# First passes of an attention kernel reordered: Q before K before the image prompt, and batch 0's Q copied by ScalarE's queue

**Trace summary.** How to read it: one execution, slowest core, us unless ns; L and a number is a source line. 1 busy time by engine, 2 the same in 40 slices (tenths; PEclk the granted TensorE clock), 3 DMA queues, 4 the chain that set the end, 5 groups by cost and what they waited for, 6 DMA issues and landing times.

```text
span 979.1 us, 25018 instructions
## 1 busy us (share of the span) xinstructions
PE 937.5 (96%) x7178; PEld 900.0 (92%) x7178; DVE 761.5 (78%) x3936; ACT 722.3 (74%) x2538; POOL 546.7 (56%) x520
## 2 busy tenths in 40 slices
PE   5589999999999999999999999999999999999995
PEld 4489999999999999999999999999999999999883
DVE  3658888777888877788888778888877888887882
ACT  3278777877877787787778777777877777787660
POOL 2517666655556665555666555566655556665331
PEclk9789999999999999999999999999999999999995
DMA  6355534444543444455444444434444454443300
GB/s 214 76 132 139 129 103 121 111 122 114 133 121 104 120 113 119 116 130 123 101 116 120 116 116 129 129 98 119 116 117 116 127 134 99 111 119 90 83 28 27
DMA packets 112201, 111.42 MB, mean 114 GB/s; under 512 B 16177, under 2 KB 107842, under 8 KB 112066
## 3 DMA queue, kind: packets, MB, share of 16 engines
q1 hardware_dynamic: 111538, 109.66, 43.1%
q10 hardware_dynamic: 528, 0.17, 0.1%
HBM read 38.17 MB, written 10.65 MB: 50 GB/s over the span
## 4 chain that ended last, share of the span: by engine, by line
PE 92%; DVE 2%; SPq 2%; ACT 1%; POOL 1%; DMA 1%; issue 1%; DVEq 0%; ACTq 0%; POOLq 0%
PE sharedP L345 31%; PE yP L461 30%; PE transP L448 14%; PE scoresP L437 7%; PE sharedP L409 5%; PE sharedP L414 3%; SPq L273 1%; PE sharedP L372 1%; PE sharedP L402 1%; ACT prob L604 1%; DMA Wq<-in_wq 0%; DVE negmax L717 0%; PE yP L323 0%; DVE yp L730 0%; POOL rnorm L944 0%
## 5 line engine op out<-in xcount | busy, mean ns | idle before, releaser
L730 DVE SCALAR_TENSOR_TENSOR yp<-yP,prob 128x116 f32<-128x116 f32 x1280 | 279.1, 274 | 118.1 <-PE yP L461 116.0
L604 ACT ACTIVATE prob<-scoresP,negmax 128x116 f32<-128x116 f32 x1280 | 356.9, 376 | 0.0
L461 PE MATMUL yP<-rhs,probT 116*128 116x138 f32 x2560 | 354.6, 281 | 0.0
L461 PEld LDWEIGHTS yP<-rhs,probT 116*128 116x128 f32 x2560 | 323.0, 190 | 0.0
L944 POOL TENSOR_TENSOR rnorm<-norm2c,expo 128x24 f32<-128x24 f32 x64 | 225.4, 3523 | 80.7 <-DVE norm2c L773 79.4
L590 ACT COPY probT<-transP 116x512 f32<-116x512 f32 x320 | 191.3, 598 | 44.3 <-PE transP L448 44.3
L717 DVE TENSOR_REDUCE negmax<-scoresP 128x4 f32<-128x464 f32 x320 | 202.1, 632 | 23.5 <-PE scoresP L437 19.5
L448 PE MATMUL transP<-ident,prob 128*116 128x128 f32 x1280 | 192.9, 273 | 0.8 <-ACT probT L590 0.4
L437 PE MATMUL scoresP<-ks,qs 128*128 128x240 f32 x640 | 136.8, 296 | 10.5 <-DMA qs<-qlo 6.4
L448 PEld LDWEIGHTS transP<-ident,prob 128*116 128x116 f32 x1280 | 142.3, 135 | 2.0 <-issue 2.0
L898 POOL TENSOR_TENSOR vclo<-cT,vchi 128x480 fp32r<-128x480 f32 x32 | 39.9, 1246 | 147.8 <-ACT vchi L583 147.8
(11 more groups left out here) (116 smaller groups left out, 1673.6 us busy)
## 6 DMA issues: line engine op xcount, KB each, us to landing
qs<-qhi SPq DMA_DIRECT2D x128, 96.0 KB, 2.2
ks<-kdhi SPq DMA_DIRECT2D x128, 90.0 KB, 2.2
xn_both<-in_x SPq DMA_DIRECT2D x32, 320.0 KB, 4.2
out_y<-y_both SPq DMA_DIRECT2D x32, 320.0 KB, 4.5
xT<-in_xt SPq DMA_DIRECT2D x32, 256.0 KB, 2.9
qs<-qhi SPq DMA_DIRECT2D x128, 64.0 KB, 2.0
cT<-in_ctxt SPq DMA_DIRECT2D x32, 240.0 KB, 3.0
ks<-kdhi SPq DMA_DIRECT2D x128, 60.0 KB, 2.0
```

The source lines that it names most:

```text
L461: last = mm(yP[u % 2][:, h // 2, r * YW:(r + 1) * YW], probT[:, u % 2, h, :], rhs[par][:, u // QB * 2 + h // 2, r * ZW:r * ZW + YW], start ...
L604: last = nc.scalar.activation(prob[:, (2 * par + u) % 4, h, :], sc[:, h, 0:T], ACT.Exp, bias=negmax[:, u % 2, h:h + 1])
L730: last = v.scalar_tensor_tensor(yp[:, h, :], yP[u % 2][:, h // 2, at:at + T], 1.0, prob[:, (2 * par + u) % 4, h, :], ALU.mult, ALU.mult, a ...
```

**Starting point.**

| | us |
|---|---|
| Median of 3 runs | 981.55 (981.34 to 982.27) |
| The profiled execution, its own time | 980.86 |
| Its span in the profile | 979.1 |
| TensorE matmul busy | 937.5 (96%) |
| VectorE busy | 761.5 (78%) |
| ScalarE busy | 722.3 (74%) |
| GpSimd busy | 546.7 (56%) |
| First scores of batch 0 begin | 49.80 |

**Reference program.**

```python
# x: (32, 256, 320); ctx: (32, 120, 512), its last 4 rows are the image prompt; 20 heads of 16
q = heads(x @ W_q); k_t = heads(text @ W_k); v_t = heads(text @ W_v)
probs_t = softmax(q k_t^T * 16 ** -0.5)
text_out = probs_t v_t
k_ip, v_ip = heads(ip @ W_k_ip), heads(ip @ W_v_ip)
qsem = l2norm(probs_t text)                       # 512 wide, one per head and row
fused = q k_ip^T * 16 ** -0.5 + 0.5 * qsem l2norm(ip)^T
probs_ip = softmax(fused) * mask
out = (text_out + probs_ip v_ip) @ W_out + b_out + x
```

**Change tried.** The order of the `kq` passes becomes Q01, Q2, K_ROWS, K_TRANSPOSED on all engines and in all batches, and GpSimd's work on them follows. In round -2 the image prompt runs after unit slot 7 and not after slot 4; its norms are finished in round -1. The spreading of the image prompt's K (`kdiphi`, `kdiplo`) moves from GpSimd to VectorE. GpSimd's inverse norm of the image prompt moves behind `k_blocks`. Batch 0's copies of Q are issued by ScalarE's queue; for the other batches SyncE issues Q's copies before K's.

```diff
-Q01, K_ROWS, K_TRANSPOSED, Q2 = range(KQ)
+Q01, Q2, K_ROWS, K_TRANSPOSED = range(KQ)
...
# SyncE
                 if is_batch(b + 2):
+                    if b > -2:
+                        sp.wait_ge(q_low, 2 * (b + 3))
+                        wait(sp, scores_mm, UNITS * (b + 1))
+                        copy_parts(sp, qs[par], qhi[par], qlo[par], (0, 0, 1), qs_in[par])
                     sp.wait_ge(kd_ready, b + 3)
-                    copy_parts(ks[par], kdhi, kdlo, (0, 1, 0), ks_in[par])
-                    sp.wait_ge(q_low, 2 * (b + 3))
-                    copy_parts(qs[par], qhi[par], qlo[par], (0, 0, 1), qs_in[par])
+                    copy_parts(sp, ks[par], kdhi, kdlo, (0, 1, 0), ks_in[par])
...
# TensorE
-                pe.wait_ge(w_split, 4)          # in units_may_start
+                if b == 0:                      # in vg
+                    pe.wait_ge(w_split, 4)
...
             SHARED = [(back, -2, 2), (back, -2, 3), (back, -2, 4), (vg, 1, 0), (kq, 2, Q01),
-                      (kq, 2, K_ROWS), (kq, 2, K_TRANSPOSED), (kq, 2, Q2), (back, -1, 0), (back, -1, 1)]
+                      (kq, 2, Q2), (kq, 2, K_ROWS), (kq, 2, K_TRANSPOSED), (back, -1, 0), (back, -1, 1)]
...
-                    if u == 4 and isinstance(b, int) and b == -2:
+                    if u == 7 and b == -2:
                         image_prompt()
-                    if u == 0 and isinstance(b, int) and b == -1:
+                    if u == 3 and b == -1:
+                        image_prompt_norms()
+                    if u == 8 and b == -1:
                         units_may_start()
...
# ScalarE
-                        if u == 4:
+                        if u == 7:
                             image_prompt()
                             wv_wo_high()
+                            image_prompt_values()
+                    if b == -1 and u == 0:
+                        act.wait_ge(q_low, 2)
+                        copy_parts(act, qs[0], qhi[0], qlo[0], (0, 0, 1), qs_in[0])
+                    if b == -1 and u == 3:
+                        image_prompt_norms()
...
# VectorE, in one_off_work
+                dve.wait_ge(consts_in, N_CONSTS)
+                spread_ip(kdiphi, kiphi)
+                dve.wait_ge(kip_split, 2)
+                spread_ip(kdiplo, kiplo).then_inc(kdip_ready, 1)
                 dve.wait_ge(ip_power, 1)
-                dve.wait_ge(consts_in, N_CONSTS)
                 v.tensor_scalar(diag[:, 0, :], ident[:], ipnorm[:], None, ALU.mult).then_inc(ip_diag, 1)
...
# GpSimd
-                        if isinstance(b, int) and b == -2:              # at u == 4
-                            pool.wait_ge(ip_floor, 1)
-                            g.tensor_tensor(ipnorm[:], ipnorm[:], expo[:], ALU.pow).then_inc(ip_power, 1)
-                    if u == 6 and isinstance(b, int) and b == -2:
-                        pool.wait_ge(kip_split, 2)
-                        spread(kdiphi[:], kiphi[:].bitcast(f32), B * N_IP)
-                        spread(kdiplo[:], kiplo[:].bitcast(f32), B * N_IP).then_inc(kdip_ready, 1)
                     if u == 7:
+                        low_q(b + 2, par, Q2)
+                    if u == 8:
                         k_blocks(b + 2, par, pair + 1)
-                    if u == 8:
-                        low_q(b + 2, par, Q2)
+                        if b == -2:
+                            pool.wait_ge(ip_floor, 1)
+                            g.tensor_tensor(ipnorm[:], ipnorm[:], expo[:], ALU.pow).then_inc(ip_power, 1)
```

More of the change, by code:

```diff
@@ L224, in parts_in, with copy_parts @@
             return s, 16 * COPIES * (pair + 1)
+        def copy_parts(queue, stack, hi, lo, parts, s):
+            for r in range(P // QUAD):
+                n = len(range(r, PAIRS, P // QUAD))
+                for i, part in enumerate(parts):
+                    src = (hi, lo)[part][QUAD * r:QUAD * (r + 1), 0:n]
+                    if len(src.shape) == 4:
+                        src = src.rearrange("p m e t -> p m (e t)")
+                    queue.dma_start(stack[QUAD * i:QUAD * (i + 1), r:PAIRS:P // QUAD, :].bitcast(f32),
+                                    src.bitcast(f32)).then_inc(s, 16)
         def slot(u):
@@ L262, in load_batch @@
                 sp.dma_start(cT[par][:], ctxt[b]).then_inc(batch_in[par], 16)
[L264 to L274, removed]
             load_wq()
@@ L332, in image_prompt, with image_prompt_norms @@
                 last.then_inc(ip_v_mm, 1)
+            def image_prompt_norms():
                 pe.wait_ge(ip_diag, 1)
@@ L516, in image_prompt, with image_prompt_values, image_prompt_norms @@
                 copy(kipT[0:ROWS[2], 2, :], yP[0][0:ROWS[2], 0, 2 * P:3 * P]).then_inc(kip_ready, 1)
+            def image_prompt_values():
                 act.wait_ge(ip_v_mm, 1)
                 copy(vip[:], scoresP[0][:, 0:C]).then_inc(vip_ready, 1)
+            def image_prompt_norms():
                 act.wait_ge(ip_spread_mm, 1)
@@ L665, in _, with spread_ip @@
             v.tensor_copy(Wqhi[low_rows, 2, :], Wqlo[low_rows, 2, :].bitcast(f32)).then_inc(w_split, 1)
+            def spread_ip(dst, k):
+                n = B * N_IP
+                return v.tensor_tensor(dst[:], k[:].bitcast(f32).unsqueeze(2).broadcast_to([P, KC, 2, n]),
+                                       headmask[:].unsqueeze(1).unsqueeze(3).broadcast_to([P, KC, 2, n]),
+                                       ALU.mult)
             def one_off_work():
```

**Estimate beforehand.** The prediction took TensorE to bound mid-kernel at no change per batch; at the start, a first row maximum at 52 to 54 us against 50.6, less about 1 us for the clock, gave +1.5 on 981.5: 983.0 us, range 978 to 988.

**Effect.** New time over old: 1.0282, so slower.

The changed kernel takes 1010.02 us (1009.46 to 1010.3, 4 runs) against 981.91 us for the kernel before in the same comparison. The ratio is 1.0282 with a 95% interval of 1.0264 to 1.030. So the change makes the kernel 28 us slower.

The account below looks back on a forecast made before the run.

Parts of the forecast that it names:

- TensorE is every piece of the chain in mid-kernel, and the change adds no matmul, so a batch costs the same.: Mid-kernel, per batch: with TensorE alone on the chain and no matmul added or removed, the change should cost or save nothing.
- The strongest way to a slower end: Whole kernel: copies on two queues slowing each other, or light passes making TensorE wait for VectorE; either about 988 us.
- copies on two queues: Copy queues: copies issued on two queues slow each other, giving a kernel of about 988 us.
- two light passes side by side: Each batch: K transposed followed by `back` 0 lets TensorE wait for VectorE, giving a kernel of about 988 us.
- The gain at the start: Start: both stacks of batch 0 full at about 40 to 43 us, 7 to 10 us sooner, but offset by other work.
- VectorE splits the weights later: Start: VectorE first spreads the image prompt's K (about 2 us) and waits for GpSimd's inverse norm; weights end at 35 to 38.
- ScalarE issues 12 copies before it splits batch 1's x: Start: the issues take about 7.7 us, so VectorE's low part of x ends at 39 to 41 us.
- the clearing of the stacks: Start, behind VectorE's low part of x: takes 9.9 us and now ends at 49 to 51, where it ended at 42.03.
- the spreading of G: Start: adds 2.9 us, so the first row maximum begins at 52 to 54 us and not at 50.6.
- a higher granted clock: Start: TensorE, busy up to its first scores, reaches them at a higher clock, worth about 1 us in filling the pipeline.
- The sum of the start, +1.5 us: Whole kernel: later first row maximum and clock gain together add 1.5 us to 981.5, with nothing per batch.

**Why the prediction was wrong.**

**The main cause.** Every batch has ten slots, one piece of shared work behind each unit. Q's second piece ahead of K puts K transposed one slot later, and with it GpSimd's K blocks, the spreading of K's high and low parts (`kdhi`, `kdlo`, 1.35 us each). They then run at the moment of VectorE's norms in slot 8. VectorE's `floor` and `norm2c`, which read two SBUF operands, are held until GpSimd's spreading instruction ends: 0.975 and 1.147 us in place of 0.206 and 0.115, 1.80 us a batch. The delay arrives at `oTlo`, the low part of the output, for which TensorE's second output pass in slot 9 waits, 0.67 us in the batch shown. A batch takes 29.25 us in place of 28.51. With the norms alone moved out of the way in the changed kernel, a batch took 28.51 us again and the kernel 988.97 us in place of 1010.02. With GpSimd's two spreading instructions left out and VectorE untouched, `floor` and `norm2c` took 0.228 and 0.114 us and a batch 28.50. In the kernel before, with nothing but the K blocks put in slot 8, a batch took 29.74 us. The Trainium skill states this rule on the page "SBUF — State Buffer", section "Who interferes with whom": a VectorE instruction with two SBUF inputs contends with a GpSimd instruction that reads SBUF, and the second one waits until the first has finished. The trace agrees in that `rl` (one SBUF input, 0.293 us after, 0.292 before) and `yp` (one from PSUM, 273 ns after, 274 before) are not slowed and the two named are, as is `pip` (two SBUF inputs, 746 ns after, 325 before). One measurement differs from the rule: with the K blocks in slot 8 of the kernel before, `floor` stayed held through a second GpSimd instruction that began 1.07 us after it.

**"TensorE is every piece of the chain in mid-kernel, and the change adds no matmul, so a batch costs the same."** This is the step that failed. It read a chain that holds TensorE alone as if VectorE and GpSimd had slack without limit. Before, `oTlo` ended at 530.69 and TensorE's pass began at 530.88: VectorE was 0.2 us away from the chain, with 0.52 us of idle time of its own in front of `oTlo`, and a delay of 1.8 us in slot 8 was enough. From the start of the first output pass to that of the second it was 4.83 us before and 5.57 after, 0.74 us more, which is all that a batch lost. The diff named the new slot of the K blocks, and I did not ask what VectorE does in it. The rest of the failure follows: 21.7 us of the 29.4 us of span came over 31 batches where the forecast had none.

**"The strongest way to a slower end is copies on two queues, or two light passes side by side; either gives about 988 us."** The copies on two queues cost at the start alone: with batch 0's copies of Q back on SyncE's queue the kernel still took 1003.46 us and a batch 29.25. The second half had the right symptom, TensorE waiting for VectorE in each batch, and the wrong reason. With the new order of the passes and the norms out of the way no such wait was left. With the old order of the passes and the K blocks in slot 8 the kernel took 1022.51 us. The order of the passes by itself costs nothing. The size was too small as well.

**"The gain at the start is used up by other work: VectorE splits the weights later, ScalarE issues 12 copies before it splits batch 1's x, and the clearing of the stacks and the spreading of G come behind it."** (G are the products of the context with itself, in `rhs`.) The mechanism held and the size was a little too small. The first row maximum was forecast at 52 to 54 and came at 55.10. The stacks of batch 0 were no longer what it waited for. ScalarE's 12 issues ran from 31.51 to 40.0, 8.5 us where the forecast had 7.7, `xlo` ended at 41.9 (forecast 39 to 41), the clearing of the stacks at 52.4 (49 to 51), and the spreading of G came behind it. The rows of after, timeline:

```profile
40.93 0.96 DVE L782 TENSOR_TENSOR xlo<-xT,xhi 128x768 fp32r<-128x768 f32 x1 [4.67 <-ACT xhi L588]
...
50.30 2.06 DVE L720 MEMSET ks<- 32x2400 f32 x1 [0.45 <-issue]
...
53.07 2.10 DVE L770 TENSOR_TENSOR rhs<-ip_products,ipinv 116x40 f32<-116x40 f32 x2
55.10 1.18 DVE L740 TENSOR_REDUCE negmax<-scoresP 128x4 f32<-128x464 f32 x2
```

`xlo` waited 4.67 us for ScalarE's `xhi`, which stood behind the issues. With the copies back on SyncE's queue the first row maximum came at 49.78 and the kernel's cost over the one before fell from 28.1 to 22.9 us.

The forecast's 2.9 us for the spreading of G came from the trace of the kernel before, and the hold was already in it. The last two instructions of the spreading read two SBUF operands. They took 2.12 us and ended at 44.86 with GpSimd's `kdhi` (44.79), and nothing waited for them. In the changed kernel they took 2.10 us and ended at 55.17 with `kdhi` (55.12), now right before the first row maximum. With the copies on SyncE's queue they didn't meet it and took 0.29 us.

**"TensorE comes to its first scores at a higher granted clock, worth about 1 us."** The clock came and its worth did not. At its first scores TensorE had a granted clock of 1.00, where the kernel before had 0.50, the lower of its two levels, and the four matmuls took 0.69 us in place of 1.21. But VectorE was still spreading G, so the first row maximum began 2.6 us after the scores and not 0.8, and TensorE stood 3.80 us until the first exponentials were done:

```profile
52.51 0.69 PE L441 MATMUL scoresP<-ks,qs 128*128 128x240 f32 x4 [0.89 <-DVE ks L720]
56.99 0.78 PE L441 MATMUL scoresP<-ks,qs 128*128 128x240 f32 x2 [3.80 <-ACT prob L612]
```

The clock fell in this wait, and TensorE ran on at 0.50 up to about 61 us, as the kernel before did up to about 57. With batch 0's copies of Q back on SyncE's queue the wait was 1.72 us and the clock stayed at 1.00.

**The sum of the start, +1.5 us.** It is 7.7 us in the traces. The changed kernel with the norms alone moved, which loses nothing per batch, agrees: its median is 8.4 us above that of the kernel before. 4.5 of the 7.7 us are the later row maximum. The other 3.2 us fall between it and the first `back` 0. There the chain shows the collision for the first time (`floor` 0.89 us at 79.93), TensorE waits 1.68 us, and its clock falls to 0.50 from 86 to 88 us. In the changed kernel without GpSimd's spreading from batch 2 on, which has no such collision, the stretch took 48.79 us in place of 51.07, against 47.83 before. In these single traces the collision is thus about 2.3 of the 3.2 us. The rest stays open: with the norms moved the stretch took 52.35 us, and there the chain goes through GpSimd's inverse norms up to 88.49.

**What to carry to other kernels.**

A chain that shows one engine only does not say how far the others are from it. Before a piece is moved to another slot, read the next engine's last result and the moment at which it is wanted (here 0.2 us apart), and list what each engine that shares something with the moved piece does in the new slot. A hold that costs nothing in the trace of before, as here in the spreading of G, shows which instructions can meet. Small VectorE instructions on two SBUF operands are the first to look at beside long GpSimd instructions: their busy time in the profile includes the time for which they are held, and a mean per shape that rises fivefold or tenfold with the same elements is the sign. Issues of copies on an engine's queue hold that engine too: 12 of them cost ScalarE 8.5 us here.

**What the runs showed of the hardware that was not expected.**

- A held VectorE instruction was not always let in when the first GpSimd instruction ended. With the K blocks in slot 8 of the kernel before, `floor` was held through two GpSimd instructions that follow each other (551.73 to 554.20, across the end of `kdhi` at 552.83). At the start of the same kernel `xlo`, 0.95 us elsewhere, took 4.36 us (29.29 to 33.65) across `klo`, `kdhi`, `kdlo` and a fourth GpSimd instruction. In the changed kernel `floor` ended with the first (517.81). What decides this was not tried.
- Two operands that are the same tile count as two: `floor` reads `zlo` twice and nothing else, and rose from 0.206 to 0.975 us.
- A collision of this size can be free. In the kernel before with the norms in slot 7, VectorE lost 1.69 us a batch and the batch took 28.51 us, the same as without it.
- Most of the 12 copies issued by ScalarE held it for 0.62 us each, and two for 0.87 and 0.93 us, while SyncE issued its own beside all but the first two (0.60 to 0.93 us each). That the two queues hold each other up is not shown: most of the issues side by side took no longer than those of SyncE alone in the kernel before (0.60 to 0.62 us, one of 1.21).
